# Softmax weights and modulation tables moved within the iteration of a mixture-of-experts layer

## The chip, the cores and the metric

The kernel runs on one core of one Trainium2 chip. The metric is the device time of one execution in microseconds (us). Its engines are named as in the profile: PE (TensorE, matmuls), DVE (VectorE), ACT (ScalarE), POOL (GpSimd) and SP (SyncE, which issues the DMAs here).

## What is computed

Four layers run one after another on x, 16 batches of 256 tokens by 256 features, all float32. The change lies in the first, a mixture of experts with a softmax over 77 context tokens in front of it:

```
nx = layer_norm(x) * gamma + beta
k, v = context @ Wk, context @ Wv
weights = softmax((nx @ Wq) @ k.T * 256**-0.5)        # 256 tokens x 77
evidence = weights @ v
combined = concat(nx, evidence, anchor)               # anchor: one row per batch
probs = softmax(combined @ router_W + router_b)       # 3 experts
h = silu(combined @ e_w1 + e_b1)                      # 3 x 512
routed = sum over experts of (h @ e_w2 + e_b2) * probs
g = sigmoid(silu(combined @ gate_w1 + gate_b1) @ gate_w2 + gate_b2)
x = x + g * (routed @ out_w + out_b)
```

Layers 1 to 3 are transformer blocks (self attention, cross attention, MLP), modulated by tables that come from the conditioning vector: `silu(cond) @ W_mod + b_mod` and its like. Each table depends on the batch alone, not on the tokens. The kernel works them out during the mixture.

## The kernel before

The program is three stages, one behind the other: `prepare` (weights of the mixture are brought into form), `mixture` (layer 0, the stage that the diff touches) and `blocks` (layers 1 to 3). A stage's instructions begin on every engine when the stage ahead is done.

`mixture` writes out the order of each engine by hand, as a loop of 18 iterations n = 0 to 17. In an iteration three batches are in work, one step apart: p = n is loaded and its statistics are made (`stats`, `normed`), f = n - 1 runs through normalised input, scores, softmax and evidence, and g = n - 2 runs through experts and gate. A call for a batch outside 0 to 15 does nothing. Semaphores join the engines: `.then_inc(S["wn"].sem, 1)` behind an instruction, `e.wait_ge(*S["wn"].at(f))` in front of the one that needs it. Each engine takes its own instructions in the order of the program.

The experts are computed in a split of each float32 value into a high and a low part, three products for one. `experts_in(g, i)`, i = 0 to 5, is 24 matmuls of 128x256 (L902) into one of three banks; ACT applies SiLU out of the bank (`hidden`, L585), DVE copies the result to the high part (`hidden_high`, L741), POOL subtracts to get the low part (`hidden_low`, L536), and `experts_out(g, ex)`, ex = 0 to 2, is 24 matmuls on these parts (L915). `blend(g, ex)` on DVE adds an expert's output, times its probability, to the sum (L799, L803).

The softmax of the 77 context tokens goes: PE `scores(f)`; DVE `score_max(f)` (L750, L752); ACT `weights_of(f)`, the exponential (L634); DVE `weights_normed(f)`, a reciprocal of two columns (L758) and two multiplications of 128x77 (L761); PE `weights_turned(f)`, two transposes (L991), which waits for `wn`, the semaphore of the latter; ACT `weights_out(f)` (L644); PE `evidence(f)`.

The gate uses one PSUM bank, `gb`, for three products in turn: `gate_in(g)` (L926), `gate_out(g)` (L937, 8 matmuls), which `gate_biased(g)` on DVE reads (L810), and `table_group(f)` (L1028 or L1024), a group of 256 columns of a modulation table, which `table(f)` on DVE reads (L843 and, for some groups, others). There are 16 groups, one for each f; four of them (f = 2, 5, 8 and 11) go out as rows by a DMA of SP (`store_rows`), the last layer's are made of up to four small operations. Before the first matmul of a product into a bank, `turn` puts a wait on PE for the signal of the bank's last reader:

```
def turn(bank, signal, u, k=None):
    sem, value = bank.next_turn(signal, u, k)
    if value:
        e.wait_ge(sem, value)
```

For `table_group(f)` that signal is `gp`, which `gate_biased(g)` gives; for the next `gate_in` it is `tab`, which `table(f)` gives. SP loads the weights of group p in iteration p, one iteration ahead of their use.

Of the kernel before, what the change touches and what calls it, by code (L numbers as in the profile page):

```python
# [397 lines left out]
def mixture(nc, t, mix, loads_L1, s_w1, x_out, rows, consts, chunks, spread, by_tile, buffers):  # L398
# [10 lines left out]
    with ExitStack() as stack:  # L409
# [41 lines left out]
        def live(s):  # L451
            return 0 <= s < NB
# [242 lines left out]
        def _(e):  # L695

            def stats(p):
                if not live(p):
                    return
                e.wait_ge(*x_in[p % 3].at(p // 3))  # L700
                for i in range(TT):
                    e.bn_stats(st[:, i, :], x[p % 3][:, i, :]).then_inc(S["st"].sem, 1)
                if p:
                    e.wait_ge(*S["ve"].at(p - 1))
                for i in range(TT):
                    e.wait_ge(*S["st"].at(p, i + 1))
                    ag = e.bn_aggr(mv[:, i, :], st[:, i, :])
                ag.then_inc(S["mv"].sem, 1)
# [24 lines left out]
            def hidden_high(g, i):  # L733
                if not live(g):
                    return
                turn = NE * g + i // 2
                at = 4 * (turn % 2) + 2 * (i % 2)
                e.wait_ge(*S["hs"].at(g, i + 1))
                if turn >= 2:
                    e.wait_ge(*S["ep"].at(0, turn - 1))  # L740
                e.tensor_copy(h_hl[:, 0, at:at + 2, :], h_f[:, i % 3, :, :]).then_inc(S["hh"].sem, 1)  # L741
# [12 lines left out]
            def weights_normed(f):  # L754
                if not live(f):
                    return
                e.wait_ge(*S["exp"].at(f))
                e.reciprocal(rs[:, :], sm[:, :]).then_inc(S["rs"].sem, 1)  # L758
                e.wait_ge(*S["rs"].at(f))
                for tt in range(TT):  # L760
                    ap = e.tensor_scalar(wgt[:, tt, :], wgt[:, tt, :], rs[:, tt:tt + 1], None, ALU.mult)  # L761
                ap.then_inc(S["wn"].sem, 1)
# [24 lines left out]
            def blend(g, ex):  # L787

                if not live(g):
                    return  # L790
                e.wait_ge(*S["ep"].at(g, ex + 1))
                if ex == 0:
                    e.wait_ge(*S["prob"].at(g))
                    if g:
                        e.wait_ge(*S["y"].at(g - 1))
                for tt in range(TT):
                    if ex:
                        e.wait_ge(*S["r"].at(g, 4 * ex - 1 + tt))
                    e.scalar_tensor_tensor(r[:, tt, :], eb[ex % 2].ap[:, tt, :], prob[:, tt, ex:ex + 1],  # L799
                                           r[:, tt, :] if ex else bo[:, :], ALU.mult, ALU.add).then_inc(S["r"].sem, 1)  # L800
                for tt in range(TT):
                    e.wait_ge(*S["r"].at(g, 4 * ex + 1 + tt))
                    e.scalar_tensor_tensor(r[:, tt, :], b2[:, ex, :], prob[:, tt, ex:ex + 1], r[:, tt, :],  # L803
                                           ALU.mult, ALU.add).then_inc(S["r"].sem, 1)

            def gate_biased(g):
                if not live(g):
                    return
                e.wait_ge(*S["g2p"].at(g))
                e.tensor_tensor(gp[:, :, :], gb.ap[:, :, :], bg2[:, :].unsqueeze(1).to_broadcast([P, TT, D]),  # L810
                                ALU.add).then_inc(S["gp"].sem, 1)
# [8 lines left out]
            def flip(tile, a):  # L820
                return tile[:, :, a:a + 2].rearrange("p b m -> p m b")

            def over_b(cols_):
                return cols_.unsqueeze(2).to_broadcast([P, 2, NB])

            def table(f):

                if not live(f):
                    return
                layer, j, _ = groups[f]  # L830
                tab, turned = tabs[layer], gb.ap[:, 0, 0:CC * NB].rearrange("p (m b) -> p m b", b=NB)
                e.wait_ge(*S["tm"].at(f))
                if f in gates:
                    k = gates.index(f)
                    e.wait_ge(*S["brow"].at(k))
                    if k:
                        e.wait_ge(*S["orow"].at(k - 1))
                    e.tensor_tensor(o_rows[:, 0, :], gb.ap[0:NB, 0, :], b_row[:, 0, :], ALU.add).then_inc(S["tab"].sem, 1)
                    e.wait_ge(*S["tab"].at(f, 1))
                    e.tensor_tensor(o_rows[:, 1, :], o_rows[:, 0, :], b_row[:, 1, :], ALU.mult).then_inc(S["tab"].sem, 3)  # L840
                elif layer < 3:
                    at, scale = 4 * (j // 3) + 2 * (j % 3), j % 3 == 1
                    e.scalar_tensor_tensor(flip(tab, at), turned, 1.0 if scale else 0.0,  # L843
                                           over_b(b_mod[:, layer - 1, 2 * j:2 * j + 2]), ALU.add,
                                           ALU.add).then_inc(S["tab"].sem, 4)
                elif j % 2 == 0:
                    e.tensor_tensor(flip(tab, 2 * j + 2), turned, over_b(b_aff[:, j // 2, 0:2]),
                                    ALU.add).then_inc(S["tab"].sem, 4)
                else:
                    i = j // 2  # L850
                    shift, scale = flip(tab, 4 * i), flip(tab, 4 * i + 2)
                    e.wait_ge(*S["tab"].at(f - 1))
                    e.tensor_tensor(shift, scale, over_b(ln_gb[:, i, 2:4]), ALU.mult).then_inc(S["tab"].sem, 1)
                    e.wait_ge(*S["tab"].at(f, 1))
                    e.tensor_tensor(shift, shift, over_b(b_aff[:, i, 2:4]), ALU.add).then_inc(S["tab"].sem, 1)
                    e.wait_ge(*S["tab"].at(f, 2))
                    e.tensor_tensor(shift, turned, shift, ALU.add).then_inc(S["tab"].sem, 1)
                    e.tensor_tensor(scale, scale, over_b(ln_gb[:, i, 0:2]), ALU.mult).then_inc(S["tab"].sem, 1)

            for n in range(N_ITER):  # L860
                p, f, g = n, n - 1, n - 2
                gated(g - 1)
                hidden_high(g, 0)
                input_out(f)
                router_probs(g)
                hidden_high(g, 1)
                hidden_high(g, 2)
                score_max(f)
                weights_normed(f)
                blend(g, 0)  # L870
                hidden_high(g, 3)
                stats(p)
                hidden_high(g, 4)
                normed(p)
                logits_out(f)
                hidden_high(g, 5)
                blend(g, 1)
                gate_biased(g)
                blend(g, 2)
                table(f)  # L880
            gated(NB - 1)

        @block.tensor
        def _(e):
# [5 lines that stand above are left out]
# [40 lines left out]
            def gate_out(g):  # L930
                if not live(g):
                    return
                e.wait_ge(*S["g1s"].at(g))
                turn(gb, S["gp"], g)
                for tt in range(TT):
                    for k in range(CC):
                        mm = e.matmul(gb.ap[:, tt, :], gT[:, k, tt * P:(tt + 1) * P], g2[:, k, :],  # L937
                                      start=(k == 0), stop=(k == 1))
                mm.then_inc(S["g2p"].sem, 1)
# [92 lines left out]
            for n in range(N_ITER):  # L1032
                f, g = n - 1, n - 2
                experts_in(g, 0)
                input_turned(f)
                context_turned(f)
                experts_in(g, 1)
                keys_values(f)
                experts_in(g, 2)
                scores(f)  # L1040
                experts_out(g, 0)
                experts_in(g, 3)
                weights_turned(f)
                experts_in(g, 4)
                evidence(f)
                gate_in(g)
                logits(f)
                experts_in(g, 5)
                experts_out(g, 1)
                gate_out(g)  # L1050
                experts_out(g, 2)
                table_group(f)


def blocks(nc, t, xs, tabs, rows, ident, half, eps5, eps6, WT, s_w, n_w, layer_loads, by_tile, buffers):
# [1199 lines left out]
```

## Time and profile before

| | us |
|---|---|
| median of 3 runs | 3128.91 |
| lowest, highest | 3119.53, 3132.59 |
| the profiled execution: its time | 3119.53 |
| its span (first to last instruction) | 3117.5 |

The profiled execution is the lowest of the three runs. The profile gives the span in parts: a page with the busy time of each engine, and views that show groups of instructions, the order of instructions in time, and busy time and granted clock of PE in chosen windows. Times in the views count from the start of the span. `L902` is line 902 of the program; `PEld` is PE's loading of weights, which overlaps its matmuls. The ends of matmuls are modelled, so neighbours overlap in the timeline; the distance from one start to the next is what PE spends.

### The profile page before, as it was taken

The page shows a single profiled execution, that of the slowest core. Times are in us where ns is not written, and L with a number is a line of the kernel's source. Part 1 is how long each engine was busy: PE and PEld are TensorE (multiplying, and loading weights), DVE is VectorE, ACT ScalarE, POOL GpSimd, SP SyncE. Part 2 cuts the span into 40 slices and gives each one's busy share as a digit, 9 for nine tenths or more (in the row PEclk, how much of TensorE's full clock was granted, in tenths as well). Part 3 has the DMA queues.
Part 4 walks back from the last instruction along what each step waited for, and adds up shares of the span by engine and source line. Part 5 has one row for each costly group of instructions (what it writes and reads, how often), then busy time and mean ns, then how long its engine had stood idle before and what let it go on. Part 6 is the DMA issues. An engine that isn't in the chain of part 4 may idle for free.

```text
span 3117.5 us, 58368 instructions
## 1 busy us (share of the span) xinstructions
PE 2963.0 (95%) x21972; PEld 2312.7 (74%) x21972; DVE 1621.6 (52%) x3345; ACT 1528.5 (49%) x2677; POOL 652.7 (21%) x733
## 2 busy tenths in 40 slices
PE   5999999966999999999999999999999999999997
PEld 4999999964667777777777767777777776776765
DVE  1444444434656656565655555556555555555541
ACT  2444444413455555555555545555555554555552
POOL 2333333320112212211211121112211111111111
PEclk7999999987899999999999999999999999999998
DMA  4111100004353543435345454353443544435421
GB/s 136 33 44 47 32 24 24 16 25 88 81 124 90 105 94 82 106 71 102 86 95 112 85 106 94 91 122 88 105 98 83 105 91 85 108 75 102 96 56 32
DMA packets 339527, 252.36 MB, mean 81 GB/s; under 512 B 126064, under 2 KB 328672, under 8 KB 339248
## 3 DMA queue, kind: packets, MB, share of 16 engines
q1 hardware_dynamic: 336016, 243.51, 35.5%
q10 hardware_dynamic: 3232, 5.12, 0.5%
q8 instruction: 177, 2.90, 0.4%
q14 instruction: 102, 0.84, 0.1%
HBM read 86.45 MB, written 16.97 MB: 33 GB/s over the span
## 4 chain that ended last, share of the span: by engine, by line
PE 46%; SPq 15%; issue 7%; DMA 6%; POOL 2%; DVE 2%; ACT 1%; POOLq 0%; DVEq 0%; ACTq 0%
PE gbank L2038 9%; SPq L1167 9%; PE gbank L1900 5%; PE obank L1970 5%; PE obank L1900 4%; PE score L1936 4%; DMA qc_cat<-qc_hl 4%; PE obank L1907 3%; PE gbank L1985 3%; PE obank L2016 3%; PE gbank L1907 2%; SPq L1176 2%; PE gbank L1894 2%; PE score L1999 2%; PE score L1950 2%
## 5 line engine op out<-in xcount | busy, mean ns | idle before, releaser
L1481 ACT ACTIVATE p_f<-score 128x1024 f32<-128x1024 f32 (+1 forms) x576 | 562.5, 1020 | 442.2 <-PE score L1950 336.3
L1682 DVE TENSOR_REDUCE m_a<-score 128x4 f32<-128x1024 f32 x384 | 460.0, 1220 | 198.2 <-PE score L1936 197.2
L2038 PE MATMUL gbank<-w,h_c 128*128 128x256 f32 x1536 | 438.1, 417 | 0.9 <-ACT h_c L1498 0.9
L2038 PEld LDWEIGHTS gbank<-w,h_c 128*128 128x128 f32 x1536 | 280.5, 200 | 59.7 <-issue 2.0
L902 PE MATMUL m_ps<-m_comb,m_w 128*128 128x256 f32 x2304 | 300.6, 286 | 0.0
L902 PEld LDWEIGHTS m_ps<-m_comb,m_w 128*128 128x128 f32 x2304 | 284.9, 190 | 3.1 <-issue 1.7
L1692 DVE TENSOR_REDUCE m_b<-gbank 128x4 f32<-128x308 f32 x192 | 92.2, 480 | 338.7 <-PE obank L1985 250.0
L585 ACT ACTIVATE m_hf<-m_ps,tab 128x256 f32<-128x256 f32 x192 | 80.7, 471 | 264.1 <-PE m_ps L902 264.1
L536 POOL TENSOR_TENSOR m_hhl<-m_hf,m_hhl 128x512 fp32r<-128x512 f32 x96 | 125.3, 1305 | 397.3 <-DVE m_hhl L741 397.3
L1970 PE MATMUL obank<-p_f,v_s 128*32 128x256 f32 x3072 | 204.5, 397 | 0.0
L1936 PE MATMUL score<-k_cat,q_cat 48*128 48x256 f32 x1536 | 176.7, 326 | 28.8 <-DMA k_cat<-k_hl 12.1
L1900 PE MATMUL gbank<-xT_c,w 128*128 128x256 f32 x768 | 197.9, 402 | 1.1 <-ACT xT_c L1462 1.1
L1950 PE MATMUL score<-q_cat,k_cat 50*128 50x256 f32 x1536 | 192.8, 316 | 5.8 <-ACT p_f L1481 4.4
L1368 POOL TENSOR_TENSOR res_a<-res_a,bias_a 128x512 f32<-128x512 f32 x48 | 61.0, 1270 | 629.7 <-DMA bias_a<-rows_L 629.7
L1936 PEld LDWEIGHTS score<-k_cat,q_cat 48*128 48x128 f32 x1536 | 119.0, 194 | 99.2 <-issue 75.3
L1900 PE MATMUL obank<-xT_a,w_qkv 128*128 128x256 f32 x768 | 189.3, 390 | 2.3 <-ACT xT_a L1462 2.3
L1900 PE MATMUL obank<-xT_c,w 128*128 128x256 f32 x768 | 187.9, 388 | 1.9 <-DVE vc_s L1782 1.9
L1950 PEld LDWEIGHTS score<-q_cat,k_cat 50*128 50x128 f32 x1536 | 140.1, 190 | 59.2 <-ACT p_f L1481 40.8
L1985 PEld LDWEIGHTS gbank<-kc_cat,qc_cat 48*128 48x128 f32 x768 | 109.3, 203 | 93.0 <-DMA qc_cat<-qc_hl 36.2
L1900 PEld LDWEIGHTS gbank<-xT_c,w 128*128 128x128 f32 x768 | 142.4, 195 | 44.6 <-issue 20.6
L1415 POOL TENSOR_TENSOR x_b<-x_b,res_a 128x512 f32<-128x512 f32 x48 | 60.9, 1269 | 533.7 <-DVE x_b L1814 533.7
L1900 PEld LDWEIGHTS obank<-xT_a,w_qkv 128*128 128x128 f32 x768 | 144.1, 193 | 29.2 <-ACT xT_a L1462 3.1
(226 smaller groups left out, 5286.4 us busy)
## 6 DMA issues: line engine op xcount, KB each, us to landing
k_cat<-k_hl SPq DMA_DIRECT2D x288, 128.0 KB, 3.2
q_cat<-q_hl SPq DMA_DIRECT2D x288, 128.0 KB, 4.2
qc_cat<-qc_hl SPq DMA_DIRECT2D x288, 128.0 KB, 3.6
x_a<-x_after_L SPq DMA_DIRECT2D x48, 256.0 KB, 2.8
res_a<-x_after_L SPq DMA_DIRECT2D x48, 256.0 KB, 4.8
kc_cat<-kc_hl SPq DMA_DIRECT2D x288, 38.5 KB, 2.0
x_after_L<-y_c SPq DMA_DIRECT2D x32, 256.0 KB, 2.2
bias_a<-rows_L SPq DMA_DIRECT2D x48, 128.0 KB, 4.6
```

Source lines behind the costliest of these rows:

```text
L536: e.tensor_tensor(h_hl[:, 1, at:at + 2, :], h_f[:, i % 3, :, :], h_hl[:, 0, at:at + 2, :].bitcast(F32), ALU.subtract).then_inc(S["hl"].sem, 1)
L902: mm = e.matmul(b.ap[:, m, :], w1[:, wp, k, 2 * i + m, :], c[:, cp, k, :], start=(k + wp + cp == 0), stop=(k == 3 and wp == 1))
L1167: e.dma_start(dst[at:at + QROWS:3, :, 0:width].bitcast(F32), src[:, 0, c, :].bitcast(F32)).then_inc(signal.sem, 16)
L1481: e.activation(p_f[i % 4][0:n, :], score[i % 2].ap[0:n, :, :].rearrange("p h n -> p (h n)"), ACT.Exp, scale=SCALE).then_inc(ex.sem, 1)
L1682: e.tensor_reduce(m_a[:, :, i::NPAIR].rearrange("p t h -> p h t"), score[i % 2].ap[:, :, :].rearrange("p h (t k) -> p h t k", t=TT), AX.X, ...
L1900: mm = e.matmul(bank.ap[:, m, :], w[:, i, at + m * P:at + (m + 1) * P], xT[:, i, :], start=(i == 0), stop=(i == CC - 1))
L1907: mm = e.matmul(bank.ap[:, tt, :], xT[:, i, tt * P:(tt + 1) * P], w[:, i, at:at + D], start=(i == 0), stop=(i == CC - 1))
L1936: mm = e.matmul(bank.ap[:, hf, tt * NT:(tt + 1) * NT], qm[64 * hf:64 * hf + QROWS, i, tt * P:(tt + 1) * P], km[64 * hf:64 * hf + QROWS, i, ...
L1950: mm = e.matmul(bank.ap[:, hf, kc * NT:(kc + 1) * NT], ka[64 * hf:64 * hf + QROWS + 2, i, kc * P:(kc + 1) * P], qa[64 * hf:64 * hf + QROWS ...
L1970: mm = e.matmul(bank.ap[32 * g:32 * g + 32, i % 2, :], v_s[:, kc, 8 * hf + 2 * i + j, :], pf[:, at:at + NT], start=(kc == 0), stop=(kc == ...
L1985: mm = e.matmul(view[:, j, tt, 0:CPAD], qc_cat[64 * hf:64 * hf + QROWS, 2 * i + j, tt * P:(tt + 1) * P], kc_cat[64 * hf:64 * hf + QROWS, 2 ...
L2038: mm = e.matmul(B_DOWN.ap[:, tt, :], h_c[:, k, tt * P:(tt + 1) * P], weights_of(d)["w2"][:, k, :], start=(k == 0), stop=(k == MC - 1))
```

## The change

On DVE `weights_normed(f)` moves from right behind `score_max(f)` to behind `blend(g, 0)` and `hidden_high(g, 3)`, and `table(f)` moves from behind `blend(g, 2)` to ahead of it. On PE `table_group(f)` moves from behind `experts_out(g, 2)` to ahead of it. No instruction is added, removed or altered; ACT, POOL and SP keep their order. The first part is in the loop of DVE, the last in that of PE:

```diff
                 score_max(f)
-                weights_normed(f)
                 blend(g, 0)
                 hidden_high(g, 3)
+                weights_normed(f)
                 stats(p)
                 hidden_high(g, 4)
                 normed(p)
...
                 hidden_high(g, 5)
                 blend(g, 1)
                 gate_biased(g)
+                table(f)
                 blend(g, 2)
-                table(f)
             gated(NB - 1)
...
                 experts_in(g, 5)
                 experts_out(g, 1)
                 gate_out(g)
+                table_group(f)
                 experts_out(g, 2)
-                table_group(f)
```

## Rows read from the trace of the kernel before

**Rows 1.** The page, part 1: busy time, share of the span, instructions.
```profile
PE 2963.0 (95%) x21972; PEld 2312.7 (74%) x21972; DVE 1621.6 (52%) x3345; ACT 1528.5 (49%) x2677; POOL 652.7 (21%) x733
```

**Rows 2.** Windows view, 75 to 630: length, busy time by engine, clock, DMA, GB/s.
```profile
75.00:630.00 555.00, 555.00 (x4484) 543.91 (x4484) 239.04 (x575) 231.60 (x503) 183.54 (x161) 1.00 0.10 31
```

**Rows 3.** Timeline of PE, one iteration: start, length, line, operation, tiles, shapes, count.
```profile
189.62 0.61 PE L902 MATMUL m_ps<-m_comb,m_w 128*128 128x256 f32 x3
...
207.28 0.38 PE L991 MATMUL m_ps<-ident,m_wgt 128*77 128x128 f32 x2
...
223.12 3.16 PE L915 MATMUL m_ps<-m_w,m_hhl 128*128 128x256 f32 x24
226.12 0.96 PE L1028 MATMUL m_ps<-cond_siluT,m_wtab 128*128 128x16 f32 x8
226.93 3.13 PE L902 MATMUL m_ps<-m_comb,m_w 128*128 128x256 f32 x24
```

**Rows 4.** Timeline of all engines at weights_turned; in brackets idle time and releaser.
```profile
204.34 0.17 DVE L758 RECIPROCAL m_rs<-m_sm 128x2 f32<-128x2 f32 x1 [0.79 <-ACT m_wgt L634]
204.54 0.43 DVE L761 TENSOR_SCALAR m_wgt<-m_wgt,m_rs 128x77 f32<-128x77 f32 x2
...
207.47 0.84 ACT L585 ACTIVATE m_hf<-m_ps,tab 128x256 f32<-128x256 f32 x2 [1.87 <-PE m_ps L902]
...
208.35 0.43 DVE L741 CAST m_hhl<-m_hf 128x512 fp32r<-128x512 f32 x1 [1.81 <-ACT m_hf L585]
208.69 0.75 DVE L702 BATCH_NORM_STATS2 m_st<-m_x 128x6 f32<-128x256 f32 x2
208.86 1.29 POOL L536 TENSOR_TENSOR m_hhl<-m_hf,m_hhl 128x512 fp32r<-128x512 f32 x1 [5.33 <-DVE m_hhl L741]
```

**Rows 5.** Timeline of DVE at the end of that iteration.
```profile
222.58 0.87 DVE L803 SCALAR_TENSOR_TENSOR m_r<-m_b,m_prob,m_r 128x256 f32<-128x256 f32 x2
223.51 0.69 DVE L810 TENSOR_TENSOR m_gp<-m_ps,m_bg 128x512 f32<-128x512 f32 x1
226.33 0.88 DVE L799 SCALAR_TENSOR_TENSOR m_r<-m_ps,m_prob,m_r 128x256 f32<-128x256 f32 x2 [2.12 <-PE m_ps L915]
```

**Rows 6.** Timeline of iteration n = 1, where weights_turned has no cover.
```profile
65.94 0.43 DVE L761 TENSOR_SCALAR m_wgt<-m_wgt,m_rs 128x77 f32<-128x77 f32 x2
...
66.42 0.71 PE L991 MATMUL m_ps<-ident,m_wgt 128*77 128x128 f32 x2 [2.03 <-DVE m_wgt L761]
```

**Rows 7.** Timeline beside a POOL instruction; then two source lines (ns least/median/most).
```profile
202.23 1.29 POOL L536 TENSOR_TENSOR m_hhl<-m_hf,m_hhl 128x512 fp32r<-128x512 f32 x1 [2.05 <-DVE m_hhl L741]
202.41 1.13 DVE L752 TENSOR_SCALAR m_mx<-m_mx 128x2 f32<-128x2 f32 x1
...
L752 DVE TENSOR_SCALAR m_mx<-m_mx x16: 168/1129/1133, 64.8 to 613.7; 128x2 f32<-128x2 f32 x16
...
L717 DVE TENSOR_SCALAR m_xn<-m_x,m_mv,m_rstd x32: 405/411/1384, 56.4 to 586.0; 128x256 f32<-128x256 f32 x32
```

**Rows 8.** Windows view at three idle stretches of PE: columns as in rows 2.
```profile
888.40:891.50 3.10, 0.00 (x0) 0.00 (x0) 1.71 (x3) 0.67 (x1) 2.51 (x4) 1.00 0.00 0
...
895.50:899.00 3.50, 3.50 (x12) 2.31 (x15) 0.81 (x3) 2.20 (x4) 0.01 (x1) 0.50 0.16 33
...
1313.40:1314.70 1.30, 0.04 (x3) 0.00 (x1) 0.00 (x0) 1.30 (x2) 0.00 (x0) 1.00 0.68 154
...
1325.00:1329.00 4.00, 4.00 (x17) 3.05 (x16) 2.11 (x4) 1.54 (x3) 0.00 (x0) 0.50 0.02 4
...
942.20:943.50 1.30, 0.09 (x1) 0.10 (x2) 1.30 (x3) 0.64 (x1) 0.68 (x1) 1.00 0.00 0
943.50:947.00 3.50, 3.50 (x34) 2.20 (x35) 2.39 (x7) 2.90 (x5) 1.57 (x3) 1.00 0.29 87
```

**Rows 9.** Timeline of PE, two blocks of experts_in at the stage's start.
```profile
75.51 5.03 PE L902 MATMUL m_ps<-m_comb,m_w 128*128 128x256 f32 x24
...
80.91 3.12 PE L902 MATMUL m_ps<-m_comb,m_w 128*128 128x256 f32 x24
```

## The prediction

> **What bounds the kernel now.** The page comes first: TensorE (PE) is busy 95% of the span [rows 1]. Both edits lie in the mixture (layer 0), so the windows view was asked for that stage alone. From 75 to 630 us PE is busy 555.00 of 555 us at a granted clock of 1.00, that is 2.4 GHz, while VectorE (DVE), ScalarE (ACT) and GpSimd (POOL) have half their time or more free [rows 2]. So the stage is one line of work on PE: no wait of PE ends on another engine, and each microsecond that PE is made to wait is added to the span. The stage's work ends before that of the next stage starts, so it is not given back there. Next I read PE's timeline of one iteration, from the experts_in at 189.62 us to its successor at 226.93: 37.3 us [rows 3]. Two places in it matter: the transposes of the softmax weights at 207.28 (weights_turned), which follow experts_in(g,3) without a gap, and the group of modulation matmuls at 226.12 (table_group), which follows experts_out(g,2). Then I read the other engines at those places [rows 4, 5].
>
> **Edit 1, weights_normed later on DVE.** Nothing is added or removed. Today the reciprocal and the two multiplications run at 204.34 to 204.97, 2.3 us before PE needs them [rows 4]. The cover is experts_in(g,3). After the change they stand behind blend(g,0), which is harmless (it waits for experts_out(g,0), which lies before experts_in(g,3) on PE, and takes two pairs like that of [rows 5], 1.7 us, so that it is done before 207), and behind hidden_high(g,3), which is not. That copy reads what ACT makes from the last product of experts_in(g,3), the very block in front of weights_turned on PE. So a chain that ran beside PE now lies in PE's way:
>
> experts_in(g,3) ends; ACT starts at 207.47 and takes 0.84 for two activations; DVE's copy runs 208.35 to 208.78 [rows 4]; the reciprocal (0.17) and the multiplications (0.43 from the start of the first to the end of the second) take some 0.63 from the start of the one to the end of the other [rows 4, 6], and would start at 208.69, where the next DVE instruction starts today. That gives 209.32 for the end. PE follows a DVE end by 0.05 us: in iteration n = 1, where no experts_in stands between, the multiplications end at 66.37 and the transposes start at 66.42 [rows 6]. PE would start at 209.37 in place of 207.28: **2.1 us**, the lower bound.
>
> There is more in the way. As soon as the copy ends, POOL starts its 1.29 us subtraction (hidden_low) at 208.86, to 210.15 [rows 4]. A tensor_scalar of DVE that starts beside such a POOL instruction does not run: the one on m_mx starts at 202.41, 0.18 after POOL's, and ends at 203.54, when POOL's ends (203.52). It takes 1129 ns in the median and 168 at least (in n = 1, where POOL is idle). Those on m_xn, 256 wide, take 405 ns or, the second of a pair with POOL between them, 1384 [rows 7]. The moved multiplications would start at 208.89 and 209.07, both inside POOL's instruction. If the first slips in ahead, the second waits. I let them end at 210.35: POOL's end and 0.2 for the second. PE starts at 210.40, and with the weight load no longer hidden the loss is **3.15 us**.
>
> The Trainium skill, "SBUF — State Buffer", section "SBUF: two separate sides", makes the pair of ports that VectorE and GpSimd share an exclusive lock, held for the whole instruction. "Advanced Engine Details and Errata", section "Mode Summary", lets a VectorE instruction take both ports in its two-port mode also where the dimension is odd and equal, as the 77 here. By these the wait is as I sum it; no row of this case shows the 77-wide form beside POOL, and if it needed one port only the lower bound would hold.
>
> How often: weights_turned runs 16 times, in n = 1 to 16; in n = 1 no experts_in precedes it. 15 x 3.15 = 47.3 us (15 x 2.1 = 31.5 at the lower bound).
>
> What is late next? stats(p) starts at 210.35 for 208.69, so that POOL's rstd_of(p) starts about 211.3 and is done a microsecond later; behind it stands hidden_low(g,4), whose input comes of experts_in(g,4), which now ends near 213.6 (210.5 and 3.1). ACT holds at weights_out(f) until about 210.8, and its next work, hidden(g,4), waits for the same product. So each is free again before PE asks for anything, and no third wait follows. SP's loads wait for none of these.
>
> **Edit 2, table_group ahead of experts_out(g,2), table ahead of blend(g,2).** table_group writes the bank (gb) that gate_out has just filled, and must wait until gate_biased on DVE has read it. Today the 3.0 us of experts_out(g,2) hide that. Without it: DVE is in blend(g,1) until 223.45, gate_biased starts at 223.51 and takes 0.69, to 224.20 [rows 5]. PE could have gone on at 223.12 [rows 3] and goes on at 224.25: **1.15 us**. The table group itself keeps its 0.8 us of PE, and experts_out(g,2) then waits for nothing, since hidden_low(g,5) and blend(g,0) are long done. On DVE table(f) costs 0.22 us as today and runs in the idle 2.1 us ahead of blend(g,2) [rows 5]; the four gate groups and the two with four small operations fit there too. blend(g,2) and gated now start about 0.8 us later against the next experts_in, whose end, 3.1 us after its start [rows 3], has to come before DVE's next copy: they take 2.4 us from the end of experts_out(g,2) and stay hidden. SP's store of the gate rows can go earlier and nobody waits for it. 15 iterations have both a gate_out and a table group: 15 x 1.15 = 17.3 us. The lower bound is 0 only if the wait on the bank could be passed.
>
> **The clock.** The added idle stretches hit a PE that has had a full clock since 80 us. Elsewhere in the trace a PE idle for 3.1 us from 888.4, at a granted clock of 1.00, is followed by one of 0.50, which is 1.2 GHz, up to 899 us. An idle stretch of 1.3 us at 1313.4 was followed by a low clock up to 1329, one of 1.2 us at 942.2 by none [rows 8]. So I expect the first stall (nearly 3 us of idle) to cost the clock nearly always, say 13 times of 15, and the second (0.8 us of idle) rarely. The price: the 24 matmuls of an experts_in take 5.03 us at 1.2 GHz (those of 75.51) and 3.12 us at 2.4 GHz (80.91), so a low microsecond loses 0.38, and in this stage the clock was back before those 5 us were over [rows 9]. I take 5 us, 1.9 us lost each time: 13 x 1.9 = 25 us. Bounds: 0, and the 7 us from 892 to 899 in all 15, 40 us.
>
> **Sum.** 47.3 + 17.3 + 25 = 89.6 us. Against the profiled execution's own time, 3119.53 us (span 3117.5 and 2.0 around it), that is 3209. The median of the runs shown is 3128.91, 9.4 above it, so in terms of a median I say **3219 us**, 2.9% slower. Nothing is saved against it: PE had no wait that the new orders could remove, and the earlier blend(g,0) and table(f) free what was not needed.
>
> **Rivals.**
> - *The clock holds.* Stalls alone: 64.6 us, 3193. For it: 942.2 shows that an idle stretch can pass. Against it: the first stall is as long as the one of 888.4, which did not [rows 8]. Chance 0.15.
> - *The multiplications are not held by POOL.* 15 x (2.1 + 1.15) = 48.8, with a shorter idle and some 10 falls 20 more: 3198. Against it: the other tensor_scalar forms are held [rows 7]. Chance 0.09.
> - *The clock stays low longer or falls at both stalls.* 64.6 and 15 x (2.7 + 1.4): 126 us, 3255. For it: the low clock after 1313.4, long beside its cause. Chance 0.10.
> - *Not slower: PE goes past the wait.* If PE could start experts_in(g,4), which is ready and stands behind weights_turned, the wait would vanish inside it: its 3.1 us cover the first stall and experts_out(g,2) covers the second, so the time stays at 3129. It decides as soon as one block may pass. Against it: at 1313.4 PE stood idle for 1.3 us for a DMA with other products in its program behind that wait [rows 8]. Chance 0.04. The Trainium skill, "TensorE: Matmul & The Clock Gate", section "Step-by-step: what each phase is for", says the same in other words: weight loads may be pulled ahead, matmuls stay in program order; by it this rival has no chance at all, and the sum stands.
>
> **How the numbers follow.** The forecast has 0.62, the rivals 0.15, 0.09, 0.10 and 0.04. About 0.5%, 16 us, is what a measurement of this kernel can tell from no change. All cases but the last are slower by 2% or more: slower 0.95, same 0.04, and 0.01 for a gain from something not seen. The range runs from the clock-holds case with a low median (3193 less 13) to the long-low case (3255 and 5): 3180 to 3260.
>
> **What would show it.** In the changed trace PE's weight load of the transposes waits 15 times for the multiplications on m_wgt, some 2.9 us each; the multiplications take about 1.2 us in place of 0.26; the loads of the table group wait 15 times for gate_biased (m_gp), 0.8 to 1.1 us each; an iteration takes about 43.3 us in place of 37.3; the granted clock falls below 1.00 once in most iterations, right after the transposes. From the end of the mixture on the trace is as before, shifted by some 90 us. I am wrong if multiplications beside POOL take 0.26 us, if the clock row stays at 1.00, or if PE shows no wait at these lines.

## The result, and the profile after

The changed kernel takes 3230.12 us in the median of 4 runs (3208.56 to 3248.92), the kernel before 3124.22 in 4 runs (3108.86 to 3132.59). The ratio is 1.0312, with a 95% interval of 1.0268 to 1.0357: 3.1% slower. An execution falls into one of two states, one of them some per cent slower (3248.92 is of that one), and the ratio is taken over the fast ones alone, 32 of the changed kernel, so that it is not the quotient of these two medians. The profiled execution took 3227.83 us, with a span of 3225.9.

The page of the changed kernel, busy times and the row of the granted clock in forty slices:

```profile
PE 3010.9 (93%) x21972; PEld 2351.9 (73%) x21972; DVE 1639.2 (51%) x3345; ACT 1528.7 (47%) x2677; POOL 652.1 (20%) x733
...
PEclk7999999998689999989999999999999999999998
```

PE has the same 21972 matmuls as before and is busy 48 us longer (against [rows 1]), so more than half of the 108 us of added span is idle time, and the other part is matmuls that took longer. DVE has the same instructions and is busy 17.6 us longer, 15.5 of it in the moved multiplications (see below); ACT and POOL are as before.

The view of waits, from 70 to 800 us (who waited for whom, us in total, times, longest):

```profile
PEld m_ps L991 <- DVE m_wgt L761: 47.4, 15, 3.2
...
PE m_ps L991 <- DVE m_wgt L761: 44.3, 15, 3.0
...
PE m_ps L1028 <- DVE m_gp L810: 9.6, 11, 0.9
...
PE m_ps L1024 <- DVE m_gp L810: 3.5, 4, 0.9
```

Before, PE had no such wait but the one at n = 1. Now the transposes wait 15 times for the multiplications, 2.95 us each, and the table groups 11 and 4 times for gate_biased, 0.87 us each.

The timeline of all engines at weights_turned in one iteration, which answers to [rows 4]:

```profile
227.12 0.84 ACT L585 ACTIVATE m_hf<-m_ps,tab 128x256 f32<-128x256 f32 x2 [1.87 <-PE m_ps L902]
227.99 0.43 DVE L741 CAST m_hhl<-m_hf 128x512 fp32r<-128x512 f32 x1 [2.08 <-ACT m_hf L585]
228.33 0.16 DVE L758 RECIPROCAL m_rs<-m_sm 128x2 f32<-128x2 f32 x1
228.50 1.26 POOL L536 TENSOR_TENSOR m_hhl<-m_hf,m_hhl 128x512 fp32r<-128x512 f32 x1 [5.33 <-DVE m_hhl L741]
228.53 1.46 DVE L761 TENSOR_SCALAR m_wgt<-m_wgt,m_rs 128x77 f32<-128x77 f32 x2
...
230.04 0.71 PE L991 MATMUL m_ps<-ident,m_wgt 128*77 128x128 f32 x2 [2.96 <-DVE m_wgt L761]
...
230.40 5.47 PE L902 MATMUL m_ps<-m_comb,m_w 128*128 128x256 f32 x24
...
235.67 1.21 PE L1000 MATMUL m_ps<-m_wgtT,m_v 77*128 77x256 f32 x4
```

The multiplications by themselves, in the view of their line (ns least/median/most):

```profile
L761 DVE TENSOR_SCALAR m_wgt<-m_wgt,m_rs x32: 245/256/1291, 68.7 to 717.7; 128x77 f32<-128x77 f32 x32
```

The chain stands here in PE's way: the product of experts_in(g,3) is through, ACT applies SiLU, DVE copies, the reciprocal follows, and the two multiplications start 0.03 us behind POOL's subtraction. The pair takes 1.46 us where it took 0.43 in [rows 4], and ends at 229.99; POOL's instruction ended at 229.76. It is the first of the pair that is held: it takes 1.29 us (228.53 to 229.82), and the second runs behind it in 0.25. The transposes start 0.05 us after that. Then comes the second thing to see: the next 24 matmuls take 5.47 us, for the 3.12 of a block at the full clock in [rows 9].

PE at the end of the same iteration, answering to [rows 3]:

```profile
247.10 1.89 PE L937 MATMUL m_ps<-m_g,m_gT 128*128 128x256 f32 x8
249.87 1.04 PE L1028 MATMUL m_ps<-cond_siluT,m_wtab 128*128 128x16 f32 x8 [0.88 <-DVE m_gp L810]
250.75 3.06 PE L915 MATMUL m_ps<-m_w,m_hhl 128*128 128x256 f32 x24
```

and gate_out in the kernel before, in the iteration of [rows 3]:

```profile
221.58 1.89 PE L937 MATMUL m_ps<-m_g,m_gT 128*128 128x256 f32 x8
```

gate_out starts at 247.10 and its successor at 249.87. Before, the successor of gate_out started 1.5 us after it (221.58 and 223.12); now 2.77, of which the wait for the bank, 0.88 us, is idle.

The windows view, columns as in [rows 2]. The first two are the 24 matmuls behind the first and the second of the 15 stalls; the next four go from the fourth stall (PE idle from 227.1 to 230.04) to what follows it; the last is the rest of the kernel:

```profile
101.00:104.00 3.00, 3.00 (x26) 3.00 (x27) 0.69 (x4) 0.38 (x1) 0.88 (x2) 1.00 0.02 5
144.00:147.00 3.00, 3.00 (x16) 3.00 (x16) 0.00 (x0) 0.00 (x0) 0.45 (x1) 0.50 0.00 0
...
225.00:229.10 4.10, 2.08 (x18) 1.88 (x16) 1.98 (x6) 1.09 (x3) 0.60 (x1) 1.00 0.57 225
229.30:232.00 2.70, 1.96 (x9) 1.97 (x10) 1.56 (x6) 0.38 (x1) 1.35 (x3) 0.50 0.00 0
232.00:236.00 4.00, 4.00 (x20) 4.00 (x19) 0.00 (x0) 0.10 (x1) 0.00 (x0) 0.50 0.00 0
236.20:240.00 3.80, 3.80 (x33) 3.72 (x31) 2.05 (x3) 1.84 (x5) 2.68 (x2) 1.00 0.00 0
...
792.50:3225.00 2432.50, 2328.58 (x16992) 1696.38 (x16992) 1343.28 (x2682) 1266.41 (x2113) 430.58 (x526) 0.96 0.43 92
```

The clock stayed at 1.00 behind the first stall only. Behind each of the other 14 a window put there reads 0.50, that is 1.2 GHz. At the fourth it fell between 229.1 and 229.3, while PE was still idle, and by 236.2, 6 us after the restart at 230.04, it is 1.00 again.

Where the time went is counted best between two marks on PE: the first transposes (n = 1, ahead of all that the change reaches) and the first matmul of the next stage. That one, in the timeline of the kernel before:

```profile
689.00 1.09 PE L1894 MATMUL gbank<-ident,x_a 128*128 128x128 f32 x4 [19.96 <-DVE x_a L1645]
```

and of the changed one:

```profile
792.51 1.09 PE L1894 MATMUL gbank<-ident,x_a 128*128 128x128 f32 x4 [20.03 <-DVE x_a L1645]
```

The first transposes start at 66.4 us before [rows 6] and at 69.2 after. The stretch is 622.6 us before and 723.3 after: **100.7 us** more. Of the 108.4 us between the two profiled spans, 2.8 lie ahead of it and 4.9 behind it, in layers whose program is the same. Their granted clock is what differs from one execution to the next; in the kernel before it was

```profile
689.00:3117.00 2428.00, 2326.36 (x16992) 1694.44 (x16992) 1343.15 (x2682) 1267.67 (x2113) 431.19 (x526) 0.96 0.43 92
```

and the longest of all profiled executions, that of e4 below, had

```profile
742.00:3199.00 2457.00, 2350.95 (x16992) 1712.29 (x16992) 1345.48 (x2682) 1267.00 (x2113) 430.67 (x526) 0.95 0.43 91
```

29 us more for the same instructions, at a mean clock of 0.95 for 0.96. So whole times scatter by a good half per cent, and each experiment below was read by its stretch as well as by its time. A stretch comes from one profiled execution. The low clock at its start lasted 11.9 to 13.8 us behind the first transposes in these ten executions, which moves a stretch by less than 1 us.

| kernel | first transposes | next stage's first matmul | stretch | against before | ratio of the times, 95% interval |
|---|---|---|---|---|---|
| before | 66.4 | 689.0 | 622.6 | | |
| changed | 69.2 | 792.5 | 723.3 | +100.7 | 1.0312 (1.0268 to 1.0357) |
| e1, softmax move alone | 70.7 | 766.5 | 695.8 | +73.2 | 1.0221 (1.0173 to 1.0268) |
| e2, table move alone | 69.2 | 708.6 | 639.4 | +16.8 | 1.0043 (1.0010 to 1.0075) |
| e3, ahead of the copy | 70.4 | 693.1 | 622.7 | +0.1 | 1.0009 (0.9966 to 1.0052) |
| e4, e1 with POOL later | 67.1 | 741.9 | 674.8 | +52.2 | 1.0199 (1.0143 to 1.0256) |
| e5, changed, filled | 70.7 | 758.4 | 687.7 | +65.1 | 1.0257 (1.0164 to 1.0349) |
| e6, e1 with a new cover | 70.1 | 699.2 | 629.1 | +6.5 | 1.0033 (0.9989 to 1.0078) |
| e7, e1 filled | 68.4 | 740.3 | 671.9 | +49.3 | 1.0143 (1.0078 to 1.0208) |
| e8, e1 filled in part | 68.4 | 739.7 | 671.3 | +48.7 | one run |

The kernel before was run again beside each, so its time differs from one experiment to the next. The intervals of e1 overlap with those of e4 and e7, and that of the changed kernel with that of e5; these are told apart by the stretch.

### The profile page after: what moved, and what is told of

Its sections match the earlier page's. It is cut to its first block, busy times and chain, and to the rows that moved or that the text cites. A ratio compares the mean times of both kernels' runs of the same rounds, so it can differ in the third digit from the quotient of the medians.

```text
span 3225.9 us, 58368 instructions
## 1 busy us (share of the span) xinstructions
PE 3010.9 (93%) x21972; PEld 2351.9 (73%) x21972; DVE 1639.2 (51%) x3345; ACT 1528.7 (47%) x2677; POOL 652.1 (20%) x733
## 4 chain that ended last, share of the span: by engine, by line
PE 44%; SPq 15%; issue 6%; DMA 6%; POOL 1%; DVE 1%; ACT 1%; POOLq 0%; DVEq 0%; ACTq 0%
SPq L1167 9%; PE gbank L2038 8%; PE gbank L1900 5%; DMA qc_cat<-qc_hl 4%; PE obank L1970 4%; PE score L1936 4%; PE obank L1900 4%; PE obank L1907 3%; PE gbank L1985 3%; PE obank L2016 3%; PE gbank L1907 3%; SPq L1176 2%; PE gbank L1894 2%; PE score L1999 2%; SPq L1184 1%
## 5 line engine op out<-in xcount | busy, mean ns | idle before, releaser
L902 PE MATMUL m_ps<-m_comb,m_w 128*128 128x256 f32 x2304 | 331.6, 305 | 0.0
L902 PEld LDWEIGHTS m_ps<-m_comb,m_w 128*128 128x128 f32 x2304 | 316.5, 210 | 1.4
L741 DVE CAST m_hhl<-m_hf 128x512 fp32r<-128x512 f32 x96 | 41.0, 427 | 276.5 <-ACT m_hf L585 276.5
```

What stands on the lines that cost most here:

```text
L902: mm = e.matmul(b.ap[:, m, :], w1[:, wp, k, 2 * i + m, :], c[:, cp, k, :], start=(k + wp + cp == 0), stop=(k == 3 and wp == 1))
```

## The experiments

**e1: the first move alone.** `table` and `table_group` stay where they were.

```diff
                 score_max(f)
-                weights_normed(f)
                 blend(g, 0)
                 hidden_high(g, 3)
+                weights_normed(f)
```

> Only weights_normed is moved; table and table_group stay. Theory of the prediction, with the sizes that the changed kernel's trace shows: 15 waits of PE for m_wgt, 3.1 us more from start to start each (46.8 us), and 14 falls of the clock at 2.7 us (38 us): 85 us more than before, about 3209. Rival, the clock falls because both stalls come in one iteration: the waits stay at 3.1 us, the clock row stays near 1.00, 47 us more, about 3171.

Measured: 3190.73 us beside 3126.69 for the kernel before, ratio 1.0221. The 15 waits are 2.95 us each, as in the changed kernel. The windows view behind the second, the fourth (two windows), the fifth and the ninth stall, and PE's first matmul of the next stage:

```profile
143.00:146.00 3.00, 3.00 (x27) 3.00 (x27) 0.63 (x4) 0.38 (x1) 0.89 (x2) 1.00 0.00 0
...
227.20:230.20 3.00, 3.00 (x16) 3.00 (x15) 0.36 (x3) 0.38 (x1) 0.90 (x2) 0.50 0.00 0
...
230.50:235.00 4.50, 4.50 (x36) 4.39 (x36) 2.04 (x3) 1.93 (x4) 2.02 (x2) 1.00 0.00 0
268.00:274.80 6.80, 5.99 (x27) 5.96 (x28) 1.64 (x6) 0.50 (x2) 1.43 (x3) 0.50 0.00 0
...
438.00:441.00 3.00, 1.25 (x11) 1.25 (x12) 2.54 (x8) 0.38 (x1) 1.52 (x3) 1.00 0.00 0
...
766.47 1.09 PE L1894 MATMUL gbank<-ident,x_a 128*128 128x128 f32 x4 [20.04 <-DVE x_a L1645]
```

The clock fell behind 12 of the 15 stalls (not the first, the second and the ninth), so the rival is out: one stall in an iteration is enough. But the theory's size is off too. The stretch is 73.2 us longer for the 85 expected: 46.8 of stall and 26.4 left for the clock, instead of 38. The falls are of two kinds. At the fourth stall the clock fell at 227.0, 0.3 us behind PE's restart (226.74), and was back at 230.4, 3.4 us later; PE lost 1.5 us. At the fifth it fell at 268.0, 0.8 us ahead of the restart (268.81), and was back only at 274.8, 6.8 us later; PE lost 2.7. Six of the 12 falls are of each kind, and 6 x 1.5 and 6 x 2.7 make 25. In the changed kernel the first fall is a short one, all 13 others are long.

**e2: the second move alone.** The diff is the last two hunks of the change: `table(f)` ahead of `blend(g, 2)`, `table_group(f)` ahead of `experts_out(g, 2)`.

> Only table_group and table are moved; weights_normed stays. Theory: 15 waits of PE for m_gp of 0.9 us idle, 1.15 us more from start to start, clock at 1.00 from 80 us on: 17 us more than before, about 3141. Rival, the short stall costs the clock too: at least 2 us more per iteration, 45 us or more in all, 3169 or above.

Measured: 3133.52 us beside 3126.69, ratio 1.0043 (3 to 23 us by its interval). The waits, and the windows view of most of the stage:

```profile
PE m_ps L1028 <- DVE m_gp L810: 9.6, 11, 0.9
...
PE m_ps L1024 <- DVE m_gp L810: 3.5, 4, 0.9
```

```profile
85.00:640.00 555.00, 542.75 (x4376) 527.83 (x4375) 239.39 (x570) 226.17 (x492) 180.80 (x159) 1.00 0.10 31
```

13.1 us of idle in 15 waits, 16.8 us more in the stretch, a clock of 1.00 throughout. The theory holds, in size too (17 expected); the rival is out. 12.25 of the 555 us in the window are idle, where [rows 2] has none.

**e3: half of the first move.** Behind the blend, ahead of the copy:

```diff
                 score_max(f)
-                weights_normed(f)
                 blend(g, 0)
+                weights_normed(f)
                 hidden_high(g, 3)
```

> weights_normed stands between blend(g,0) and hidden_high(g,3), so half of the first move: behind the blend, but ahead of the copy. Table and table_group stay. Theory: it is the copy alone, which waits for the product in front of weights_turned, that puts the chain in PE's way; no wait of PE, iteration 37.3 us, the time of before within 5 us. Rival, the blend too delays the multiplications enough (they end 1.7 us later): any wait of PE at the transposes shows it.

Measured: 3127.25 us beside 3126.69, and a stretch of 622.7 us for 622.6. The windows view of the stage:

```profile
85.00:640.00 555.00, 555.00 (x4496) 543.72 (x4496) 241.70 (x580) 233.13 (x509) 184.68 (x162) 1.00 0.10 31
```

No idle time at all. Being 1.7 us later is free, since experts_in(g,3) still covers it. Of the two places that DVE's chain was moved to, the one that costs is behind the copy, whose input is the product that had been the cover.

**e4: POOL kept away from the multiplications.** As e1, and the subtraction waits for them:

```diff
                 e.wait_ge(*S["hh"].at(g, i + 1))
+                if i == 3 and live(g + 1):
+                    e.wait_ge(*S["wn"].at(g + 1))
                 e.tensor_tensor(h_hl[:, 1, at:at + 2, :], h_f[:, i % 3, :, :], h_hl[:, 0, at:at + 2, :].bitcast(F32),
                                 ALU.subtract).then_inc(S["hl"].sem, 1)
```

> As the kernel with the softmax move alone, and POOL's hidden_low(g,3) waits for the multiplications, so that POOL is idle beside them. Theory (DVE's tensor_scalar is held by POOL's instruction): each multiplication takes 0.26 us, the wait of PE falls from 2.95 to 1.9 us, 2.1 us more from start to start, 31.5 us in 15 iterations; if the clock still falls it costs 20 to 38 us more: 3156 to 3195, with every wait about 1.0 us shorter than in the softmax move alone. Rival, the multiplications are slow there for a reason of their own (their place behind the copy): they still end near 1.6 us after the copy and PE's wait stays at 2.95.

Measured: 3181.86 us beside 3126.69, ratio 1.0199. The timeline of all engines at one stall (two lines were added to the program, so its line numbers are two higher):

```profile
259.09 0.43 DVE L743 CAST m_hhl<-m_hf 128x512 fp32r<-128x512 f32 x1 [2.08 <-ACT m_hf L587]
259.43 0.16 DVE L760 RECIPROCAL m_rs<-m_sm 128x2 f32<-128x2 f32 x1
259.62 0.43 DVE L763 TENSOR_SCALAR m_wgt<-m_wgt,m_rs 128x77 f32<-128x77 f32 x2
...
260.11 0.33 PEld L993 LDWEIGHTS m_ps<-ident,m_wgt 128*77 128x77 f32 x2 [2.13 <-DVE m_wgt L763]
...
260.20 1.27 POOL L538 TENSOR_TENSOR m_hhl<-m_hf,m_hhl 128x512 fp32r<-128x512 f32 x1 [5.93 <-DVE m_wgt L763]
```

The same place behind the same copy, and the pair takes 0.43 us again; PE's wait is 1.93 us. So 1.02 us of each stall was POOL's subtraction holding the multiplications, and the rival is out. The windows view behind one of the stalls:

```profile
219.20:222.40 3.20, 3.20 (x16) 3.20 (x17) 0.70 (x4) 0.38 (x1) 2.10 (x3) 0.50 0.00 0
222.60:230.00 7.40, 7.40 (x62) 7.29 (x62) 2.37 (x5) 2.77 (x6) 2.68 (x2) 1.00 0.00 0
```

The clock still fell behind 13 of the 15 (not the first and the sixth), but each fall was of the short kind: it came between 0.03 us ahead of PE's restart and 1.1 us behind it, and the clock was back 3.4 us later. 52.2 us in the stretch less 15 x 2.1 for the stalls leaves 21 us, 1.6 us a fall.

**e5: the changed kernel, with PE kept at work in the first stall.** The wait on `vS` lets the added matmuls start only when ACT has read their half of the bank.

```diff
             def weights_turned(f):
                 if not live(f):
                     return
+                if f:
+                    e.wait_ge(*S["vS"].at(f))
+                    for k in range(22):
+                        e.matmul(fb[1].ap[:, 1, :], w1[:, 0, k % 4, 0, :], comb[(f - 1) % 2][:, 0, k % 4, :],
+                                 start=True, stop=True)
                 e.wait_ge(*S["wn"].at(f))
```

> The changed kernel with both moves, and 22 matmuls of 128x256 on PE just ahead of weights_turned in each of the 15 iterations; they write an unused half of the bank and their result is read by nobody. They take 22 x 0.123 = 2.7 us at the full clock, within the 3.1 us that PE has to wait. Theory (the third part of the loss is the clock, not a wait): the granted clock stays at 1.00 from the mixture's start, the block of experts_in behind the transposes takes 3.1 us in place of 5.5, an iteration 41.6 us in place of 44.4: 38 us less than the changed kernel, about 3190. Rival (the clock falls for another cause, or the slow block has another cause such as POOL's reads): the block stays at 5.5 us and the time at 3220 to 3230.

Measured: 3199.24 us beside 3112.72 for the kernel before, ratio 1.0257 (1.0164 to 1.0349); by the whole times alone that can't be told from the 1.0312 of the changed kernel. The stretch can: 687.7 us for 723.3, 35.6 less. One stall, and the window of the stage:

```profile
224.50 2.80 PE L991 MATMUL m_ps<-m_comb,m_w 128*128 128x256 f32 x22
...
226.11 1.48 DVE L761 TENSOR_SCALAR m_wgt<-m_wgt,m_rs 128x77 f32<-128x77 f32 x2
...
227.64 0.21 PEld L996 LDWEIGHTS m_ps<-ident,m_wgt 128*77 128x77 f32 x2 [0.55 <-DVE m_wgt L761]
...
227.84 3.12 PE L902 MATMUL m_ps<-m_comb,m_w 128*128 128x256 f32 x24
...
230.79 1.03 PE L1005 MATMUL m_ps<-m_wgtT,m_v 77*128 77x256 f32 x4
```

```profile
85.00:640.00 555.00, 539.22 (x4328) 522.34 (x4326) 235.34 (x527) 211.65 (x458) 167.59 (x147) 1.00 0.10 30
```

The added matmuls end when the multiplications do, all but 0.34 us. The block behind the transposes takes 3.12 us for 5.47. The clock stays at 1.00, and what is left in the stretch, 65.1 us, is the two stalls: 15 x 3.12 and 15 x 1.15 make 64. So the third part of the loss is the clock, and it hangs on PE's idle time: with the same waits for DVE, but PE at work in them, no fall is left.

**e6: the first move with a cover again.** As e1, and on PE:

```diff
                 experts_in(g, 3)
-                weights_turned(f)
                 experts_in(g, 4)
-                evidence(f)
+                weights_turned(f)
                 gate_in(g)
-                logits(f)
+                evidence(f)
                 experts_in(g, 5)
+                logits(f)
```

> The softmax move alone, and on PE weights_turned goes behind experts_in(g,4), evidence behind gate_in(g) and logits behind experts_in(g,5), so that another block of 24 matmuls stands between the copy's product and the transposes. Theory (only the missing cover costs): the multiplications are still held by POOL and end 3.1 us after experts_in(g,3), just when experts_in(g,4) ends; PE's wait at the transposes is under 0.3 us, the clock stays at 1.00, the time is that of before within 10 us. Rival (the order on DVE costs in a second place, such as stats or logits_out): other waits of PE appear and the stage's iteration stays over 38 us.

Measured: 3141.98 us beside 3125.29, ratio 1.0033 (0.9989 to 1.0078). The weight load of the transposes still waits a little, the clock holds:

```profile
PEld m_ps L991 <- DVE m_wgt L761: 4.6, 15, 0.3
```

```profile
85.00:640.00 555.00, 553.46 (x4450) 539.27 (x4450) 255.16 (x572) 229.24 (x503) 185.31 (x161) 1.00 0.10 31
```

The multiplications are as late as in e1 (the pair takes 1.48 us), and the stretch is 6.5 us longer than before for e1's 73.2: 0.3 us for each weight load that is not hidden, and a little more. No other wait of PE appeared and an iteration is 0.4 us longer, so the rival is out too. The move of the softmax weights is thus nearly free where another block covers it. It gains nothing either, and no kernel of this study is faster than the one before.

**e7: e1 filled** with the 22 matmuls of e5, to have the clock's share without the second move.

> The softmax move alone, with the same 22 matmuls of 128x256 ahead of weights_turned, whose result nobody reads. Theory: the wait of 3.1 us from start to start stays, the clock does not fall: 15 x 3.1 = 47 us more than before and 27 us less than the softmax move without them in the stage (its iterations 40.4 us). Rival (the clock's share in the changed kernel came from the second move): no gain over the softmax move alone.

Measured: 3179.11 us beside 3125.29, ratio 1.0143 (1.0078 to 1.0208). The stretch is 671.9 us for e1's 695.8: 23.9 less (27 expected), and 49.3 more than before (47 expected). An iteration takes 40.6 us (37.3 and a fifteenth of 49.3). The rival is out: the first move alone carries a clock loss.

**e8: filled in part**, 14 matmuls in place of 22.

> The softmax move alone, with 14 instead of 22 matmuls of 128x256 ahead of weights_turned (their result is read by nobody), so that PE is left idle for about 1.3 us in each of the 15 iterations: between the 0.9 us that cost no clock and the 1.9 us that cost it nearly each time. If the clock holds, the stage is as long as with 22 matmuls, 672 us from the first transposes to the next stage's first matmul; if it falls as it does after 1.9 us, 1.6 us more per iteration, about 693 us.

Measured in one execution: 3173.52 us beside 3128.70, a stretch of 671.3 us. The wait that is left, and the clock:

```profile
PE m_ps L996 <- DVE m_wgt L761: 19.2, 15, 1.3
```

```profile
85.00:640.00 555.00, 537.11 (x4325) 523.56 (x4325) 237.58 (x536) 215.03 (x464) 170.90 (x151) 1.00 0.10 30
```

1.28 us of idle in each iteration, and no fall. The stretch is that of e7, since PE's start at the transposes is set by DVE in both.

## Why the prediction was right, and where it was not

- *PE alone carries the stage, so each added wait of PE is added to the span.* Borne out: in e2 13.1 us of idle gave 16.8 us of stretch, each wait being 0.25 us dearer than its idle time, and in e7 and e8 the same stall gave the same stretch with the idle time filled or not.
- *The copy, not the blend, puts the chain in PE's way.* Shown by e3 (+0.1 us) against e1 (+73.2).
- *2.1 us for the bare chain, 3.15 with POOL.* Measured: from one block's start to the next, 230.04 less the 226.92 where the transposes would have begun is 3.12; with POOL away the wait is 1.02 us shorter (e4). The first multiplication took 1291 ns and the second 256; that each would take 1.2 us, as the prediction's last part said, was a misreading of the pair: only the first is held, the second follows it at once. The trace does not bear out the prediction's picture of the first slipping in ahead of POOL and the second waiting either, but the end of the pair, 0.2 us behind POOL's, is the same.
- *1.15 us for table_group.* Measured 16.8 us in 15 iterations, 1.12 each.
- *No third wait.* The table of waits has none; the two stalls and the clock make up the stretch. 46.8 and 17 of the 100.7 leave 36.9 for the clock, and its 14 falls, read one by one, cost 13 x 2.7 and 1.5, which is 36.7.
- *PE does not go past a wait.* With experts_in(g,4) ready behind the transposes, it stood idle 15 times for 2.95 us. The row that the prediction names for the DMA wait at 1313.4 [rows 8] shows the idle stretch alone; the timeline there has the matmul at 1314.70 idle for 1.26 us until a DMA.
- **The clock, 25 us, is the term that was mis-sized.** It measured 36.9 us in the changed kernel. The count was nearly right (14 falls for 13). The price of a fall was not: 2.7 us for 1.9, by two errors. A low microsecond lost 0.44 (24 matmuls from start to start in 5.27 us for 2.96), not 0.38: the block of 5.03 us had run its last half microsecond at the full clock. And the forecast took 5 us of low clock, because the stage's first block, at 75.51 us, had got the clock back before it ended [rows 9]; that block was the tail of a low stretch that ran from 66.2 to 79.9 us, so it bounds nothing. The stretch of 7 us behind 888.4 [rows 8] would have been the better row: in the changed kernel the clock was still at 0.50 up to 236.0 and back by 236.2, 6 us after the restart at 230.04, and the price is read off directly: the transposes, the block and the matmuls of evidence take 6.48 us from 230.04 to 236.52, for 3.77 at the full clock (207.28 to 211.05). The rival of a longer low clock was right in this half; in its other half, falls at the second stall too, it was not (e2 has none).
- The iteration took 44.3 us (209.35 to 253.66 on PE) for the 43.3 predicted, the same term. The rest of the kernel was 4.9 us longer, by its clock, where the prediction had it unchanged.

The sum made against the profiled execution, 3209, was 19 us short of 3227.83: 12 for the clock, 5 for the later layers, 3 ahead of the stretch, less 1 for the stalls. In terms of medians, 3219 was 11 short of 3230.12, within the range. By the ratio the whole loss is 97 us (84 to 112), nearer to the forecast of 90 than the 108 us between the two profiled spans; that part of the closeness is scatter of the whole times and owes nothing to the reasoning.

How long a low time lasts goes with when the clock falls. It was 6.8 us where the fall came 0.7 to 1.1 us ahead of PE's restart (13 of the 14 falls of the changed kernel, 6 of 12 in e1), and 3.4 us where it came about at the restart or up to 1.3 us behind it (the other one, the other 6, all 13 in e4). So e4's shorter idle stretches cost less by the kind of fall and not by their number. What stays open is what sets the moment of a fall, and why the clock held behind the first of the 15 stalls (and behind three of 15 in e1, two in e4), though the idle stretch was as long as the others.

## What to carry to other kernels

Before an operation is moved on an engine that has time to spare, look at what it will stand behind: if that waits for the very product that has been hiding it, the whole chain from that product goes onto the bounding engine, whatever the engine's own idle share. In a stage that PE fills, price a stall as its length plus the clock: in this stage idle stretches of 0.9 and 1.3 us cost no clock, those of 1.9 and 2.95 us a further 1.5 or 2.7 us nearly each time. These prices belong to this stage: behind the 1.3 us at 1313.4 the clock did fall [rows 8]. And look at what POOL starts at the same moment as a short DVE instruction; a third of the first stall came from there (1.02 of 3.12 us).

## What the runs showed of the hardware

- DVE's tensor_scalar of 128x77 float32 is held by a POOL tensor_tensor that starts 0.03 us ahead of it, to about 0.06 us beyond its end (228.53 and 1.29 us, against 229.76): 1291 ns, where the same instruction takes 256 alone. The second of the pair is not held. The trace agrees here with the lock that the Trainium skill, "SBUF — State Buffer", section "SBUF: two separate sides", describes, and e4 shows it by taking POOL away.
- The granted clock fell from 2.4 to 1.2 GHz behind 14 of 15 idle stretches of 2.95 us (12 of 15 in e1), behind 13 of 15 of 1.93 us, and behind none of 15 of 1.28 us or of 0.88 us, each with full-clock matmuls before it. A fall 0.7 to 1.1 us ahead of PE's restart lasted 6.8 us, one about at it or behind it 3.4 us. At 1.2 GHz 24 matmuls of 128x256 took 5.27 us from the first's start to that of what followed (230.40 to 235.67), for 2.96 at 2.4 GHz (207.41 to 210.37).
